# Layer 1 attention with the product of probabilities and values one query block later

**Profiler page.** How to read it: one execution, slowest core, us unless ns; L and a number is a source line. 1 busy time by engine, 2 the same in 40 slices (tenths; PEclk the granted TensorE clock), 3 DMA queues, 4 the chain that set the end, 5 groups by cost and what they waited for, 6 DMA issues and landing times. The chain is left out here.

```text
span 1151.7 us, 25794 instructions
## 1 busy us (share of the span) xinstructions
PE 1009.5 (88%) x8789; PEld 672.7 (58%) x8789; DVE 787.1 (68%) x2367; ACT 708.1 (61%) x1262; POOL 331.2 (29%) x458
## 2 busy tenths in 40 slices
PE   5968999999999999999869999958788887999974
PEld 3761333333333333333359999955566667999953
DVE  4759889888888887888138888748654333333356
ACT  4620466666666655666768888738734447777553
POOL 2031277500000000000003555530047721666620
PEclk9985799999999987999889999988989998999997
DMA  5531623231113111300416666341143343444252
GB/s 140 138 101 56 211 93 92 80 103 41 37 37 103 41 37 33 95 19 2 133 58 202 194 196 203 107 112 48 38 121 96 101 107 122 151 145 156 75 148 74
DMA packets 130390, 116.46 MB, mean 101 GB/s; under 512 B 26643, under 2 KB 115068, under 8 KB 130266
## 3 DMA queue, kind: packets, MB, share of 16 engines
q1 hardware_dynamic: 117466, 85.11, 26.5%
q0 software_dynamic: 11680, 29.36, 7.6%
q10 hardware_dynamic: 1120, 0.40, 0.2%
HBM read 74.35 MB, written 39.55 MB: 99 GB/s over the span
## 5 line engine op out<-in xcount | busy, mean ns | idle before, releaser
L1139 ACT ACTIVATE probs<-ps 128x1024 f32<-128x1024 f32 (+3 forms) x384 | 290.8, 813 | 196.8 <-PE ps L1048 137.1
L1166 DVE CUSTOM_DVE_ANT_0 masked<-ps,strip_q 128x384 bf16<-128x384 f32 (+3 forms) x512 | 233.2, 485 | 28.6 <-PE ps L1011 24.5
L1011 PE MATMUL ps<-ks,qs 48*128 48x512 bf16 (+3 forms) x768 | 230.6, 350 | 18.0 <-DVE maxima L1166 6.5
L1271 POOL DMA_INDIRECT y_rows<-y,places x156 | 155.6, 998 | 138.0 <-DVE y L1303 93.7
L1169 DVE TENSOR_REDUCE maxima<-ps 128x1 f32<-128x512 f32 x256 | 176.2, 688 | 25.8 <-PE ps L1011 23.0
L1064 PE MATMUL ps<-probs,vs 128*32 128x256 f32 (+3 forms) x2048 | 182.5, 432 | 0.3 <-ACT o_sb L1129 0.3
L1011 PEld LDWEIGHTS ps<-ks,qs 48*128 48x128 bf16 x768 | 63.8, 94 | 189.6 <-DVE maxima L1166 52.1
L1038 PE MATMUL ps<-qs,ks 51*128 51x512 bf16 (+3 forms) x768 | 155.5, 338 | 9.2 <-ACT probs L1139 7.4
L718 POOL DMA_INDIRECT x_slots<-XN,slot_of x128 | 125.1, 977 | 59.2 <-issue 37.7
L828 POOL COPY vs<-V 128x256 f32<-128x256 f32 x16 | 6.3, 405 | 249.5 <-PE ps L1064 249.4
L2119 ACT ACTIVATE hid<-ps,vec 128x256 f32<-128x256 f32 x156 | 59.1, 485 | 28.5 <-PE ps L1255 28.4
(11 more groups left out here) (263 smaller groups left out, 1769.9 us busy)
## 6 DMA issues: line engine op xcount, KB each, us to landing
x_slots<-blank POOLq DMA_DIRECT2D x6, 1872.0 KB, 12.7
w<-in_L_ffn_w_dram SPq DMA_DIRECT2D x86, 128.0 KB, 2.8
wg<-in_L_ffn_wg_dram SPq DMA_DIRECT2D x39, 256.0 KB
picked<-in_L_ffn_w_dram SPq DMA_DIRECT2D x39, 256.0 KB
picked<-y_rows SPq DMA_DIRECT2D x32, 256.0 KB, 5.4
xs<-x_slots SPq DMA_DIRECT2D x19, 288.0 KB, 2.9
picked<-x_slots SPq DMA_DIRECT2D x19, 288.0 KB
qk_parts<-probs SPq DMA_DIRECT2D x36, 128.0 KB, 2.4
```

The source lines that it names most:

```text
L1011: pe.matmul(ps[:, bank, 0:w], qs[g][rows, a, qb * P:(qb + 1) * P], ks[g][rows, a, kt * TILE:kt * TILE + w], start=True, stop=True).then_in ...
L1139: act.activation(probs[:, s % 2, 2 * pair:2 * pair + 2, 0:w], ps[:, 2 + 2 * (k % 2):4 + 2 * (k % 2), 0:w], ACT.Exp)\
L1166: dve.tensor_tensor_reduce(masked[:, BANKS.index(bank), 0:w], ps[:, bank, 0:w], strip_q[:, TILE - w:], 1.0, NEG, ALU.add, ALU.max, accum_o ...
L1271: pool.indirect_dma_start(y_rows[layer], bass.IndirectOffsetOnAxis(ap=places[:, s % PLACES, j:j + 1], axis=0), y[:, s % 2, j, :], None, bo ...
```

**Timings so far.**

| | before |
|---|---|
| time, median of 3 runs (lowest to highest) | 1149.78 us (1144.98 to 1152.77) |
| the profiled execution's own time, and its span | 1153.36 us, 1151.7 us |
| granted TensorE clock, mean | 0.942 |
| busy over the span: PE, DVE, ACT, POOL | 88%, 68%, 61%, 29% |

**Task.**

```python
def _L1_attn_ref(x, Wq, Wk, Wv, Wo):
    q = jnp.einsum('bse,ek->bsk', x, Wq)
    k = jnp.einsum('bse,ek->bsk', x, Wk)
    v = jnp.einsum('bse,ev->bsv', x, Wv)
    scores = jnp.einsum('bqk,bsk->bqs', q, k)
    S = scores.shape[-1]
    causal_mask = jnp.triu(jnp.ones((S, S), dtype=bool), k=1)
    scores = jnp.where(causal_mask[None], -jnp.inf, scores)
    attn = jax.nn.softmax(scores * Wq.shape[1] ** (-0.5), axis=-1)
    out = jnp.einsum('bqs,bsv->bqv', attn, v)
    return jnp.einsum('bqv,vo->bqo', out, Wo)
...
x = x + _L0_attn_ref(xn, ...) + _L0_ffn_ref(xn, ...)
xn = _layernorm(x, axis=-1)
x = x + _L1_attn_ref(xn, ...) + _L1_ffn_ref(xn, ...)
```

**Change tried.** The values of a block become a function, `values(qb)`, with the same waits and the same matmuls as before. In the loop over the blocks the call comes one block later: behind the turning of block `qb` and the scores of block `qb + 2` stand the values of block `qb - 1`, none in the first turn of the loop, and the values of the last block come behind the loop. No other engine's program is changed.

```diff
+                    def values(qb):
+                        pe.wait_ge(t_out, b * T_USES + T_P[qb + 1] + 2)
+                        pe.wait_ge(y_out, b * BLK + qb + 1)
+                        for kb in range(qb + 1):
+                            m = pe.matmul(ps[:, 2 + qb % 2, 0:D], p_t[:, qb % 2, kb, :],
+                                          v_all[:, bass.ds(b * BLK + kb, 1), :].squeeze(1),
+                                          start=(kb == 0), stop=(kb == qb))
+                        m.then_inc(y_ready, 1)
+
                     pe.wait_ge(q_in[slot], (b - slot) * 8 + 16)
                     scores(0)
                     scores(1)
@@ -1938,13 +1947,9 @@
                                                for kb in range(h * HALF, min((h + 1) * HALF, qb + 1))])
                         if qb + 2 < BLK:
                             scores(qb + 2)
-                        pe.wait_ge(t_out, b * T_USES + T_P[qb + 1] + 2)
-                        pe.wait_ge(y_out, b * BLK + qb + 1)
-                        for kb in range(qb + 1):
-                            m = pe.matmul(ps[:, 2 + qb % 2, 0:D], p_t[:, qb % 2, kb, :],
-                                          v_all[:, bass.ds(b * BLK + kb, 1), :].squeeze(1),
-                                          start=(kb == 0), stop=(kb == qb))
-                        m.then_inc(y_ready, 1)
+                        if qb > 0:
+                            values(qb - 1)
+                    values(BLK - 1)
```

**Effect.** Change in run time: -0.72%.

| | before | after |
|---|---|---|
| time, median of 13 runs each | 1144.87 us | 1139.17 us |
| lowest to highest | 1143.61 to 1152.77 us | 1133.3 to 1147.73 us |
| ratio, 95% interval | | 0.9928 (0.9905 to 0.9952) |
| span of the profiled execution | 1151.7 us | 1131.6 us |

The ratio is a gain of 8.2 us of 1144.87 us, by its interval 5.5 to 10.9 us; the means of the 13 runs lie 8.0 us apart, the medians only 5.7 us. The two profiled spans lie 20.1 us apart, and the change has only part of that: 9.5 us stand ahead of the first scores of the attention stage, in code that is the same. Those scores begin at 847.12 us before and at 837.65 us after; the granted clock ahead of them was 0.94 and 0.95. From here on all times of the stage are counted from its first scores, in each kernel's own trace.

The account below looks back on a forecast made before the run. TensorE was taken to bound the kernel, mainly waiting for ScalarE's copies. Rows gain 9.4 us, but SyncE's end at about 942.3 instead of VectorE's 951.09 leaves 8.8 us: 1149.8 - 8.8 = 1141.0 us, between 1136.5 and 1146.5.

Parts of the forecast that it names:

- the main part of this step: End of the attention stage: SyncE, held by queries then small loads, ends last at about 942.3, VectorE at about 941.7.
- A row's gain: Layer 1 attention: tail waits before values of blocks 6 and 7 go; 2.35 us a row, 9.4 us for four.
- the head of the row: First blocks of a row: about 0.4 us of waiting before block 1's values, against 0.2 to 0.3 us lost near block 2.
- the new wait before the turning of block 2: Near block 2, 0.2 to 0.3 us comes back, as its turning stands too early for its exponentials.
- SyncE's shift: Second row's last scores come earlier by 2.35 us and block 4's values, 1.33 us: SyncE ends 3.7 us earlier.
- The strongest way to a slower kernel: Last three rows: granted clock falls from 1.00 to 0.89, adding some 8 us; about 1152 us, no separate chance given.

**Why the prediction was right, and where its terms were off.**

**The cause.** The kernel became 0.7% faster because TensorE hardly waits for ScalarE's copies any more: its matmuls stood idle for them for 10.6 us of the stage before, and for none of it after. Before the change TensorE finished turning a block's probabilities and then stood still until ScalarE had copied them out of PSUM, because the product that reads the copies was its next instruction. The change puts other work there. In the second batch row the time between the start of the turning of block 6 and its values was 2.45 us, where the changed kernel goes on to the values of block 5 0.76 us after the same start: 1.69 us of waiting. For block 7 it was 1.77 us against 0.93 us: 0.84 us. With the order of before and the wait for the copies alone taken away (the products read a constant tile) the row fell from 25.52 to 21.77 us, below the 22.37 us of the change. So the waits account for the gain of a row, and no better timing of the scores is needed to explain it.

**What the end of the stage did with it.** The attention itself ended 12.8 us earlier, counted from the stage's first scores, but the next stage began only 9.4 us earlier. SyncE had become the last to reach the barrier that ends the stage: it ended at 94.46 us, 3.3 us behind VectorE's last addition at 91.18 us. With part of SyncE's small loads issued earlier and nothing else altered, the stage shrank by another 2.2 us, to 93.21 us, while the attention stayed at 91.15 us. In the changed kernel SyncE's small loads held it for all but the last 0.7 us, in which it waited for the last of GpSimd's scatters to land; with the small loads earlier it was that scatter alone, and it landed 2.2 us sooner. The prediction had the main part of this step: that SyncE holds its load of queries for the second row's last scores, then issues its small loads, and would end last, if only 0.6 us behind VectorE. It had nothing for the scatter.

**The sizes.** The forecast was 8.8 us off 1149.8 us, 1141.0 us, and the median measured was 1139.17 us. That the two times are so close is in part luck. The 1149.8 us were the median of three runs, and 13 runs of the same kernel gave 1144.87 us; the medians lie 5.7 us apart. The gain is better judged by the ratio, 0.9928 or 8.2 us (5.5 to 10.9), and by the stage in the traces, 9.4 us. Those are near 8.8 us, but by errors that partly met:

- A row's gain was mis-sized: 2.35 us forecast, 3.14 us measured (25.21 to 22.07 us from scores to scores). The forecast added the idle times that the trace shows ahead of TensorE's matmuls in the row's last two blocks, 1.52 and 0.74 us. These are counted from a modelled end of the matmul before; the distance between starts gives 1.69 and 0.84 us. It left out 0.23 us before the values of block 3, which shows only as idle time of the weight loads, and about 0.2 us that two runs of products take less when they stand back to back (3.56 us before, 3.35 us after). At the head of the row, blocks 0 to 2, the change gained 0.26 us net, where the forecast had about 0.1 us. Together these are 3.2 us, of which the values of block 5 take back 0.14 us, as they need 1.53 us from start to start in their new place and 1.39 us before. The forecast of 0.2 to 0.3 us for the new wait before the turning of block 2 came true: 0.20 us as idle time, 0.31 us by the starts.
- SyncE's shift was mis-sized too: 3.7 us forecast, 4.4 us measured. Its second load of queries went out 5.1 us earlier, by the first row's 3.4 us and by 1.7 us within the second, where the forecast had 2.35 and 1.33 us. Behind its small loads 0.7 us was lost again, and SyncE's queue names the cause: it waited 0.7 us for the last scatter to land, a wait that the kernel before doesn't have.

As SyncE's end caps the stage, the row's error of 0.8 us, 3.4 us over four rows, hardly reached the total; only the 0.7 us by which SyncE's shift was off did.

**What the two halves of the change are worth.** With only block 6's product moved behind the next turning, the second row took 24.11 us and the stage 99.05 us; with all blocks moved but that one, 23.80 us and 97.79 us. The kernel before took 25.52 and 104.81 us, the whole change 22.37 and 95.42 us. (The rows are counted here from one row's first maximum on VectorE to the next's.) The halves give 1.4 and 1.7 us of the row's 3.15 us, and add up. Each leaves a wait that the other fills. Where only block 6's product moves, block 5's is already done, and the turning of block 7 waits 1.14 us for the copy that empties its PSUM bank. Where all but block 6's move, the product of block 7 waits its 0.74 us as before.

**The clock.** The strongest way to a slower kernel that the forecast named was a loss of TensorE's clock under denser work. It didn't come: in the stretches of the second and third row the granted clock stayed at 1.00 (2.4 GHz), with matmuls busy 93 to 96% of the time instead of 85 to 87%. Over all that follows the stage it was 0.94 in both traces.

**How the busy rows should be read.** In the second row, at the same granted clock of 1.00, the matmuls' busy time fell from 21.77 to 21.16 us, though the same 142 matmuls ran, while the weight loads' stayed at 16.52 and 16.49 us. Over the stage the matmuls were busy 86% of the time before and 92% after, the weight loads 65% and 71%. So the matmuls' row showed less room than the weight loads' row. The Trainium skill, "Perfetto Trace Analysis", section "Identifying the Most-Contended Engine", states that the matmuls' busy share "is not a good measure of how close you are to roofline", because pipelined matmuls look smaller in the trace, and names the busy share of the weight loads as one of two measures to take instead. The trace agrees: with the waits gone the same matmuls look 0.61 us smaller in a row, and the weight loads only 0.03 us.

**What to carry to other kernels.**

Where an in-order engine must hand its result to another and take it back (turn, copy, multiply), let one block's worth of its other work stand between, and check that this work is longer than the round trip; here 1.8 us of products cover 1.0 us of copies. Count the last turns of a loop by themselves, since the work that fills the gap in the middle (the scores two blocks ahead) is gone there. And before a gain is added up over a stage, list when every engine reaches the barrier at its end: here 3.4 us of 12.8 were lost to an engine that had only small loads to issue and a scatter to wait for.

**What was unexpected in the hardware's numbers.**

A stall on TensorE was longer than the idle time ahead of its matmuls showed: 1.69 against 1.52 us, and 0.84 against 0.74 us, by the starts of neighbouring instructions. And the weight loads' row showed waits that the matmuls' row hid altogether, as 0.40 us before the values of block 3 of the second row, of which 0.23 us came off the row:

```profile
883.81 0.97 PEld L1944 LDWEIGHTS ps<-v_all,p_t 128*128 128x128 f32 x8 [0.40 <-ACT p_t L1969]
...
894.35 1.64 PEld L1944 LDWEIGHTS ps<-v_all,p_t 128*128 128x128 f32 x14 [1.76 <-ACT p_t L1969]
```

The second of these is the wait before the values of block 6: 1.76 us by the weight loads, 1.52 us by the matmuls, 1.69 us by the starts.
